# Edge stage of a ViT block: gray built in a PSUM bank, both magnitudes summed by one VectorE reduction, moments of two tiles from one operation

**Trace summary.** How to read it: one execution, slowest core, us unless ns; L and a number is a source line. 1 busy time by engine, 2 the same in 40 slices (tenths; PEclk the granted TensorE clock), 3 DMA queues, 4 the chain that set the end, 5 groups by cost and what they waited for, 6 DMA issues and landing times.

```text
span 315.2 us, 5479 instructions
## 1 busy us (share of the span) xinstructions
PE 233.4 (74%) x1840; PEld 133.6 (42%) x1840; DVE 237.5 (75%) x439; ACT 179.4 (57%) x287; POOL 206.1 (65%) x333
## 2 busy tenths in 40 slices
PE   0699669929871118988888937849778979888974
PEld 0244234404320004866666722325444635555643
DVE  4788979957668956564455278969979988988893
ACT  5446315448965650185676534657678749758840
POOL 7634843497989659985768001385889588767771
PEclk9999999969996558999999995898999979999999
DMA  6999536360099961978996300033344663854667
GB/s 201 272 264 305 187 101 201 109 226 0 34 213 225 315 114 23 224 158 192 225 192 132 70 0 3 0 67 67 69 100 103 100 145 57 176 119 105 145 156 200
DMA packets 80234, 44.07 MB, mean 140 GB/s; under 512 B 44621, under 2 KB 79821, under 8 KB 80207
## 3 DMA queue, kind: packets, MB, share of 16 engines
q1 hardware_dynamic: 80200, 43.74, 59.3%
q10 hardware_dynamic: 10, 0.03, 0.0%
HBM read 29.31 MB, written 4.49 MB: 107 GB/s over the span
## 4 chain that ended last, share of the span: by engine, by line
DVE 27%; POOL 27%; issue 16%; PE 12%; ACT 6%; DMA 5%; SPq 5%; POOLq 0%; DVEq 0%; ACTq 0%
POOL toe L734 6%; PE psum L1080 4%; POOL fr L530 3%; POOL nr L530 3%; POOL h L750 3%; DVE ptm L1580 3%; ACT img L843 2%; DMA img<-in_x_dram 2%; DMA h<-seam_rows 2%; DVE st L1395 2%; DVE toe L1576 2%; DVE z L1443 2%; POOL mixed L618 2%; PE psum L1094 2%; POOL sm L530 2%
## 5 line engine op out<-in xcount | busy, mean ns | idle before, releaser
L995 PE MATMUL psum<-mixed,bparts 128*128 128x512 f16 x288 | 66.8, 392 | 20.9 <-POOL mixed L618 20.9
L995 PEld LDWEIGHTS psum<-mixed,bparts 128*128 128x128 f16 x288 | 28.3, 100 | 57.5 <-issue 15.0
L734 POOL TENSOR_SCALAR toe<-toe,ptm 128x1024 f16<-128x1024 f32 x31 | 34.7, 1121 | 20.9 <-DVE ptm L1592 18.8
L928 ACT ACTIVATE raw<-psum,gsc 128x1024 f32<-128x1024 f32 x32 | 35.5, 1111 | 19.4 <-PE psum L1140 7.5
L1140 PE MATMUL psum<-wgT,mixed 128*128 128x512 bf16 x128 | 36.4, 411 | 10.3 <-ACT mixed L916 10.2
L1576 DVE TENSOR_TENSOR toe<-psum,raw 128x1024 f32<-128x1024 f32 x30 | 36.6, 1219 | 9.7 <-ACT raw L928 8.0
L1493 DVE SCALAR_TENSOR_TENSOR h<-psum,ksc,h 128x512 f32<-128x512 f32 x16 | 15.9, 993 | 29.2 <-PE psum L1094 29.1
L1580 DVE TENSOR_REDUCE ptm<-toe 128x1 f32<-128x1024 f32 x30 | 36.4, 1212 | 0.5
L1140 PE MATMUL psum<-wuT,mixed 128*128 128x512 bf16 x128 | 36.2, 409 | 0.0
L618 POOL TENSOR_TENSOR mixed<-gray_b,mixed 128x512 f16<-128x512 f32 x16 | 19.8, 1240 | 23.6 <-ACT mixed L807 23.4
L1159 PE MATMUL psum<-wdT,toe 128*128 128x256 f16 x256 | 33.2, 273 | 0.0
(11 more groups left out here) (232 smaller groups left out, 530.4 us busy)
## 6 DMA issues: line engine op xcount, KB each, us to landing
img<-in_x_dram SPq DMA_DIRECT2D x16, 768.0 KB, 5.8
toe<-filters SPq DMA_DIRECT2D x14, 512.0 KB, 6.5
out_dram<-h SPq DMA_DIRECT2D x32, 128.0 KB, 2.1
toe<-filters SPq DMA_DIRECT2D x14, 256.0 KB, 7.4
raw<-in_L_ffn_w_gate_dram SPq DMA_DIRECT2D x1, 1024.0 KB, 8.4
img<-in_L_ffn_w_up_dram SPq DMA_DIRECT2D x1, 1024.0 KB, 12.1
img<-in_L_ffn_w_down_dram SPq DMA_DIRECT2D x1, 1024.0 KB, 14.8
gray_b<-filters SPq DMA_DIRECT2D x2, 512.0 KB, 10.2
```

The lines of the kernel that those rows point to most:

```text
L734: pool.tensor_scalar(pq[:, n % QR, :], prod[:, n % PR, :], ptm[:, 2, n % TR:n % TR + 1], HMAGIC, op0=ALU.mult, op1=ALU.add).then_inc(s_pq, 1)
L928: nc.scalar.activation(gate[:, c % 2].rearrange("p (j n) -> p j n", j=2), psum[:, 0:2, :], ACT.Silu, scale=gsc[:, 0, bass.ds(n, 1)]).then_ ...
L995: last = T.matmul(dst, bparts[:, bp, 3 * o + dx, :], gparts[:, u % PS, gp, :, dx:dx + H], start=(dx + i == 0), stop=(dx + i == 4))
```

**Starting point.**

| | us |
|---|---|
| median of 3 runs | 318.19 (318.16 to 319.93) |
| the profiled execution, its own time | 317.05 |
| its span in the trace | 315.2 |
| TensorE matmul busy | 233.4 (74%) |
| VectorE busy | 237.5 (75%) |
| ScalarE busy | 179.4 (57%) |
| GpSimd busy | 206.1 (65%) |

**Computes.**

```python
def tok(x, scharr):                       # x (16, 3, 256, 256)
    gray = einsum('bchw,c->bhw', x, (0.2989, 0.587, 0.114))[:, None]
    edges = conv2d(gray, scharr, padding='SAME')      # two maps, 3 x 3 taps
    return sqrt(square(edges)).sum(axis=1) / 2        # |gx| + |gy|, halved

h = tok(x, scharr)                        # (16, 256, 256)
h = h + attn(layernorm(h), ...)           # y = causal convolution of each channel with K, plus D * xn
h = h + ffn(layernorm(h), w_gate, w_up, w_down)       # ternary weights, 8-bit activations
```

**Change tried.** Gray is now built up in PSUM bank 4: ScalarE writes red there, VectorE adds green in place, and then adds blue while it writes SBUF. Bank 4's other use, the transposed powers, moves to bank 7. The ScalarE magnitudes and their SBUF maps are gone; one VectorE `tensor_reduce` with absolute value reads both PSUM banks of a unit and writes `h`, and TensorE's reuse of those banks waits for it. `bn_stats` gets two tiles of 256 interleaved, so that what it keeps as moments of even and of odd elements are the moments of the two tiles; the chains then need no step that merges them. In ScalarE's loop `high_gray` comes before `red`. The filter products and the mode matrices stand one unit later.

```diff
--- before.py
+++ after.py
@@ -40,7 +40,7 @@
     GROUPS = ((0, 4), (4, 8), (8, 12), (12, 14), (14, 16))
     NG_A = len(GROUPS)
     NG_P = 3
-    CHAIN = 14
+    CHAIN = 12
     PATCH_AT = (6, 9, 13, 15, 17)
     STATS_AT = {7: ((0, 0),), 8: ((0, 1),), 10: ((1, 0),), 11: ((1, 1),), 14: ((2, 0), (2, 1)), 16: ((3, 0), (3, 1)), 17: ((4, 0), (4, 1))}
     CHAIN_AT = (8, 11, 14)
@@ -110,7 +110,7 @@
         raw = (raw0[:, :], img[:, 0:WN], img[:, WN:2 * WN])
         gray_b = sb("gray_b", [P, GS * 2 * H], fp32)
         gray = gray_b[:, :].rearrange("p (u b w) -> p u b w", u=GS, b=2)
-        maps = toe[:, (TS - 2) * BLOCKS:].rearrange("p (u o n) -> p u o n", u=2, o=2)
+        gray_bank = bank[4].rearrange("p (b w) -> p b w", b=2)
         slot32 = [toe[:, i * BLOCKS:(i + 1) * BLOCKS] for i in range(TS - 1)] + [gray_b[:, :]]
 
         toe_slot = [m.bitcast(fp16).rearrange("p (j l c e) -> p j l c e", l=P, c=CR, e=2) for m in slot32]
@@ -191,7 +191,8 @@
         bias = sb("bias", [P, S2, H], fp32)
         ksc = sb("ksc", [P, 6], fp32)
 
-        st = sb("st", [P, 2, 8, 6], fp32)
+        st = sb("st", [P, 2, UG, 6], fp32)
+        token_moments = [st[:, r].rearrange("p a (e k) -> p (a e) k", e=2) for r in range(2)]
         nr = sb("nr", [P, 3, 4, 8], fp32)
         nri = sb("nri", [P, 8], i32)
         fst = sb("fst", [P, GT, 6], fp32)
@@ -261,7 +262,6 @@
         s_ghi = sem("s_ghi")
         s_glo = sem("s_glo")
         s_edge = sem("s_edge")
-        s_abs = sem("s_abs")
         s_h = sem("s_h")
         s_st = sem("s_st")
         s_nr = sem("s_nr")
@@ -591,21 +591,14 @@
 
                 pool.wait_ge(s_st, 2 * (g + 1))
                 v, y, t, d = (nr[:, g % 3, i, :] for i in range(4))
-                me, se, mo, so = (st[:, g % 2, :, i] for i in (1, 2, 4, 5))
-                factor = (1.0 + EPS) / ZS ** 2
-                tt(v, se, so, ALU.add)
-                tt(d, me, mo, ALU.subtract)
-                tt(t, me, mo, ALU.add)
-                ts(v, v, factor / H, (EPS / ZS) ** 2, ALU.mult, ALU.add)
-                tt(d, d, d, ALU.mult)
-                ts(d, d, factor / 4, None, ALU.mult)
-                tt(v, v, d, ALU.add)
+                mean, m2 = (token_moments[g % 2][:, :, i] for i in (1, 2))
+                ts(v, m2, (1.0 + EPS) / ZS ** 2 / H, (EPS / ZS) ** 2, ALU.mult, ALU.add)
                 tt(y, v, half_power[:, :], ALU.pow)
                 tt(d, y, y, ALU.mult)
                 tt(d, d, v, ALU.mult)
                 ts(d, d, -0.5, 1.5, ALU.mult, ALU.add)
                 tt(y, y, d, ALU.mult)
-                ts(t, t, -0.5, None, ALU.mult)
+                ts(t, mean, -1.0, None, ALU.mult)
                 pool.tensor_tensor(d, t, y, op=ALU.mult).then_inc(s_nrp, 1)
 
             def clear(i):
@@ -794,9 +787,9 @@
 
             def red(u):
                 act.wait_ge(s_img[u % UG], 16 * (u // UG + 1))
-                if u >= GS:
-                    act.wait_ge(s_glo, u - GS + 1)
-                nc.scalar.activation(gray[:, u % GS], img_u[:, u % UG, :, 0, :], ACT.Copy, scale=GRAY[0] * XS).then_inc(s_red, 1)
+                if u:
+                    act.wait_ge(s_gray, u)
+                nc.scalar.activation(gray_bank, img_u[:, u % UG, :, 0, :], ACT.Copy, scale=GRAY[0] * XS).then_inc(s_red, 1)
 
             def high_gray(u):
                 act.wait_ge(s_gray, u + 1)
@@ -809,12 +802,6 @@
             def band_high():
                 act.wait_ge(s_taps32, 1)
                 nc.scalar.activation(bparts[:, 0], band[:, :, :], ACT.Copy).then_inc(s_bhi, 1)
-
-            def magnitudes(u):
-                act.wait_ge(s_edge, u + 1)
-                if u >= 2:
-                    act.wait_ge(s_h, u - 1)
-                nc.scalar.activation(maps[:, u % 2], psum[:, 2 * (u % 2):2 * (u % 2) + 2, :], ACT.Abs).then_inc(s_abs, 1)
 
             def token(u):
 
@@ -853,17 +840,15 @@
             high_gray(1)
             red(2)
             for k in range(TAIL):
-                if 1 <= k <= NU:
-                    magnitudes(k - 1)
                 if k in PATCH_AT:
                     patch(PATCH_AT.index(k))
                 if k == 1:
                     act.wait_ge(s_angle, 1)
                     nc.scalar.activation(ang[:, 3], ang[:, 2], ACT.Sin).then_inc(s_sin, 1)
+                if k + 2 < NU:
+                    high_gray(k + 2)
                 if k + 3 < NU:
                     red(k + 3)
-                if k + 2 < NU:
-                    high_gray(k + 2)
                 for u in TOKENS_AT.get(k, ()):
                     token(u)
 
@@ -987,7 +972,7 @@
                     pe.wait_ge(s_band, 1)
                 pe.wait_ge(s_glo, u + 1)
                 if u >= 2:
-                    pe.wait_ge(s_abs, u - 1)
+                    pe.wait_ge(s_h, u - 1)
                 for o in range(2):
                     dst = bank[2 * (u % 2) + o]
                     for dx in range(3):
@@ -1006,7 +991,8 @@
 
             def powers_transposed():
                 pe.wait_ge(s_pow, 1)
-                T.transpose(bank[4][:, 0:P], powers, ident32[:, :]).then_inc(s_powT, 1)
+                pe.wait_ge(s_kmax, 1)
+                T.transpose(bank[7][:, 384:512], powers, ident32[:, :]).then_inc(s_powT, 1)
 
             def weight_total(i):
 
@@ -1026,7 +1012,7 @@
 
             def largest_tap():
 
-                pe.wait_ge(s_kmax, 1)
+                pe.wait_ge(s_sw, 1)
                 T.transpose(bank[7][0:1, 0:P], ksc[:, 0:1], ident32[:, :]).then_inc(s_kmT, 1)
 
             def largest_spread():
@@ -1039,7 +1025,7 @@
                     edges(k)
                 if k == 3:
                     modes_transposed()
-                if k == 6:
+                if k == 7:
                     filter_products()
                 if k == 9:
                     powers_transposed()
@@ -1052,7 +1038,7 @@
 
                 if i == 0:
                     pe.wait_ge(s_sw, 1)
-                    pe.wait_ge(s_abs, NU - 1)
+                    pe.wait_ge(s_h, NU - 1)
                     pe.wait_ge(s_zlo, NU // 2)
                 else:
                     pe.wait_ge(s_sprod, 2 * i)
@@ -1325,10 +1311,10 @@
 
                 dve.wait_ge(s_powT, 1)
                 for lo, n, to in ((0, 2 * N, 0), (0, N, 2 * N)):
-                    ins = V.tensor_scalar(state_w[:, 0, to:to + n], bank[4][:, lo:lo + n], WS, None, ALU.mult)
+                    ins = V.tensor_scalar(state_w[:, 0, to:to + n], bank[7][:, 384 + lo:384 + lo + n], WS, None, ALU.mult)
                 link(ins)
                 for lo, n, to in ((0, 2 * N, 0), (0, N, 2 * N)):
-                    ins = V.scalar_tensor_tensor(out=state_w[:, 1, to:to + n], in0=bank[4][:, lo:lo + n], scalar=WS,
+                    ins = V.scalar_tensor_tensor(out=state_w[:, 1, to:to + n], in0=bank[7][:, 384 + lo:384 + lo + n], scalar=WS,
                                                  in1=state_w[:, 0, to:to + n], op0=ALU.mult, op1=ALU.subtract)
                 ins.then_inc(s_sw, 1)
 
@@ -1374,15 +1360,20 @@
             def to_gray(u):
                 dve.wait_ge(s_red, u + 1)
                 dst, q = gray[:, u % GS], u % UG
-                V.scalar_tensor_tensor(out=dst, in0=img_u[:, q, :, 1, :], scalar=GRAY[1] * XS, in1=dst, op0=ALU.mult, op1=ALU.add).then_inc(s_g1, 1)
+                V.scalar_tensor_tensor(out=gray_bank, in0=img_u[:, q, :, 1, :], scalar=GRAY[1] * XS, in1=gray_bank, op0=ALU.mult, op1=ALU.add)\
+                    .then_inc(s_g1, 1)
                 dve.wait_ge(s_g1, u + 1)
-                V.scalar_tensor_tensor(out=dst, in0=img_u[:, q, :, 2, :], scalar=GRAY[2] * XS, in1=dst, op0=ALU.mult, op1=ALU.add).then_inc(s_gray, 1)
+                if u >= GS:
+                    dve.wait_ge(s_glo, u - GS + 1)
+                V.scalar_tensor_tensor(out=dst, in0=img_u[:, q, :, 2, :], scalar=GRAY[2] * XS, in1=gray_bank, op0=ALU.mult, op1=ALU.add)\
+                    .then_inc(s_gray, 1)
 
             def edge_sum(u):
 
-                dve.wait_ge(s_abs, u + 1)
-                V.tensor_tensor(h[:, tokens_of(u), :].rearrange("p b w -> p (b w)"), maps[:, u % 2, 0], maps[:, u % 2, 1],
-                                op=ALU.add).then_inc(s_h, 1)
+                dve.wait_ge(s_edge, u + 1)
+                V.tensor_reduce(h[:, tokens_of(u), :].rearrange("p b w -> p (b w)"),
+                                psum[:, 2 * (u % 2):2 * (u % 2) + 2, :].rearrange("p o n -> p n o"), axis=AX.X, op=ALU.add,
+                                apply_absolute_value=True).then_inc(s_h, 1)
 
             def token_stats(g, half):
                 a, b = GROUPS[g]
@@ -1391,8 +1382,8 @@
                     dve.wait_ge(s_patch[g], 16)
                     if g >= 2:
                         dve.wait_ge(s_nrp, min(g - 1, NG_P))
-                for i in range(count * half, count * half + count):
-                    ins = V.bn_stats(st[:, g % 2, i, :], h[:, 2 * a + i, :])
+                for i in range(count // 2 * half, count // 2 * (half + 1)):
```

(16 more changed lines are left out.)

**Predicted.** The edge stage, with TensorE waiting for GpSimd's low gray behind its statistics chains, was taken to hold up everything after it. Terms 5 + 2 + 1 + 1 - 2 = 7 us off 318.2 gave 311.0 us, range 305.5 to 317.0.

**Outcome.** The edit saved 3.5% of the run time.

| | before | after |
|---|---|---|
| median, us | 318.18 (317.45 to 319.93) | 306.88 (305.96 to 308.77) |
| ratio to before | | 0.9654, 95% interval 0.9615 to 0.9693 |
| profiled execution, its own time / span, us | 317.05 / 315.2 | 305.96 / 304.1 |
| VectorE busy, us | 237.5 | 236.6 |
| ScalarE busy, us | 179.4 | 164.8 |

The account below looks back on a forecast made before the run.

Parts of the forecast that it names:

- Chains on GpSimd: Edge stage: six of fourteen steps leave each GpSimd token-statistics chain, two of three on the path; gives back 5 us.
- VectorE's extra work: Edge stage: the sum of two maps grows from 844 to an estimated 1200 ns, 5.7 us in all; charged 2 us.
- long cases of the second gray operation: VectorE in the edge stage: cases up to 1.5 us should end, as operands no longer both sit in SBUF.
- Chains on VectorE: End of the edge stage: the two last statistics chains lose five small operations each, about 2 us.
- Magnitudes off ScalarE: A 1.0 us step between TensorE and VectorE leaves every unit; about 1 us gained at the edge stage's end.
- Filter products later: TensorE in the edge stage: filter products one unit later should give 1 us of stall.
- The other side: TensorE waits for VectorE's sum before bank reuse; 0.4 us a unit plus lockstep waits eat the gain: 321 us; slower 0.10.
- The lockstep over the single gray bank: Edge stage: one gray bank ties ScalarE and VectorE together; should stay under 4 us a unit.

**Why the prediction was right in sign and range, and 4 us short.**

**The main cause.** Before, small steps of GpSimd, above all the chains of token statistics, stood in GpSimd's queue ahead of the low parts of gray that TensorE waited for. The first two chains took 8.46 and 7.69 us on the path; after the change they take 3.7 us each. TensorE's waits for the low parts, 10.0 us in all beside the one at the start (the longest, 6.06 us, behind the first chain), are gone, and the second half of the edge stage (from VectorE's eighth to its sixteenth sum of edges) shrank from 37.8 to 31.1 us, 6.7 of the 11.1 us won. Two parts of the change shorten the chains, and each alone brings most of the gain. With only the interleaved moments (eight steps instead of fourteen) the kernel took 0.977 of the time before (0.970 to 0.984); with only gray in PSUM (all fourteen steps, but faster ones, and ScalarE's new order) it took 0.976 (0.971 to 0.981). With both, and the magnitudes still on ScalarE, it took 0.967 (0.960 to 0.974), and with the whole change 0.965; the product of the two single ratios would be 0.954. In the second half of the stage either part alone brings 37.8 us to 33.1 or 33.7 us, and both together without the rest leave 33.3 us, for they remove the same wait: of the 6.06 us behind the first chain 2.4 us are left with the moments alone, 1.6 us with gray alone, and none above 0.3 us with both. What is left there goes with the magnitudes: with them off ScalarE it is 31.1 us, and VectorE then works 28.8 us of it.

**Chains on GpSimd, forecast 5 us: right mechanism, too small.** The forecast said that the chains hold back the low parts of gray, and that six steps fewer at some 0.6 us give 5 us. It put the end of the first chain at 67.5 us (it was 68.42 us) and took the 20.9 us that TensorE waits for low gray as the room for this; 10.9 us of them are the wait for the first unit, which stays. And it took the other steps as they were, but they got faster too. With the old moments and gray in PSUM, in the kernel after, the fourteen steps took 5.5 us instead of 8.46 us. A step over 128x8 elements took 0.20 to 0.25 us beside a gray operation of VectorE with one operand in PSUM, and in most cases 0.49 to 0.75 us beside a gray operation or a sum with both in SBUF, such as 0.74 us beside the sum of two SBUF maps in the very execution in which it took 0.20 us beside the gray operation. By the Trainium skill, SBUF — State Buffer, "Who interferes with whom", a VectorE instruction with two SBUF inputs contends with a GpSimd instruction that reads SBUF, whoever issues first keeps the shared pair to the end of its instruction, and `tensor_reduce` on trn2 never contends. The traces agree: the steps of 0.20 and 0.74 us stand in the places that it names, and the reduction that took over the sum, which reads PSUM alone, ran at 1186 to 1225 ns in all 16 cases, where the sum of two SBUF maps ran at 679 to 1616 ns.

**VectorE's extra work, forecast as a cost of 2 us: the step that failed.** The sum did grow as estimated, to 1216 ns (1200 ns was the estimate), 5.9 us in all. The forecast set against it that long cases of the second gray operation would end, and still charged 2 us. They ended, and the two gray operations went from 22.9 to 20.6 us. But the first half of the stage (from VectorE's second to its eighth sum) became 2.7 us shorter instead of longer. What the charge left out is that GpSimd's small filter steps get faster as well: VectorE had waited 3.1 us for their values there, and no longer waits. With gray put back into SBUF in the kernel after, this half took 32.1 us against 30.1 us, though these waits came to 0.5 us only; there VectorE itself worked 30.6 us instead of 28.4 us. So the 2 us are shown, and that they go with the gray move; how they split into waits and longer operations differs between kernels, and ScalarE's order went with gray each time. The longer sum cost nothing that shows: with gray alone moved and the old sum the half took 30.1 us, with the new sum and the old moments 30.2 us.

**How the 4 us add up.** Measured by stretches of the profiled executions, the first half gave 2.7 us, the second half 6.7 us, the way to the last chain 2.6 us, the way to the first matmul with the filter cost 1.2 us, and the rest gave 0.4 us. Against the forecast, the charge of 2 us that turned into a gain of 2.7 us is the largest difference, 4.7 us; the second half gave more than the 5 us of the chains, and two smaller differences, the filter products and the 1.2 us, go the other way. That the first difference alone is close to the whole miss (7 forecast, 11.3 measured) is chance.

**Chains on VectorE, forecast 2 us: as forecast.** The stretch from the last sum to the end of the last chain went from 17.7 to 15.1 us; with the old moments put back it was 17.3 us, so the moments are worth 2.2 us of it.

**Magnitudes off ScalarE, forecast 1 us: seen in the stage, undecided in the whole.** The forecast had this at the end of the stage. It shows in the second half: with the magnitudes put back that took 33.3 instead of 31.1 us, and two more pairs of kernels that differ by this (and by the place of the filter products) show 2.2 and 1.5 us. In the whole the ratio was 0.967 (0.960 to 0.974) against 0.965, or 0.972 by the medians, so its price lies between nothing and some 2 us.

**Filter products later, forecast 1 us: not seen.** With them put back one unit the ratio was 0.966 (0.959 to 0.973) against 0.965, and both halves of the stage were the same within 0.1 us. In the kernel after, VectorE has no wait above 0.3 us between 22 and 82 us, so a stall of TensorE there is hidden.

**The other side, 321 us.** The rival was that TensorE, which now waits for VectorE's sum before it reuses a bank, loses more than is won. TensorE did come to wait for it, but only 4.0 us in four waits, inside a stage that had become shorter. The lockstep over the single gray bank, the other fear, cost little: VectorE's waits for ScalarE's red went from 2.1 to 2.7 us.

**Against the gain.** From the last chain to the first matmul with the filter the kernel after needs 11.0 us instead of 9.8 us. The timeline of the kernel after shows the second set of state products there:

```profile
108.32 0.61 PE L1048 MATMUL psum<-zhi,state_w 128*128 128x512 f16 x1 [0.79 <-DVE img L1428]
108.72 0.63 PE L1049 MATMUL psum<-zlo,state_w 128*128 128x512 f16 x1
```

and the timeline of the kernel before the same set:

```profile
120.52 0.39 PE L1062 MATMUL psum<-zhi,state_w 128*128 128x512 f16 x1 [0.79 <-DVE img L1443]
120.74 0.38 PE L1063 MATMUL psum<-zlo,state_w 128*128 128x512 f16 x1
```

Both follow 13.4 and 13.0 us of idle TensorE and one earlier set of products at 0.61 to 0.63 us each, yet the set after runs at a granted clock of 0.50 (1.2 GHz) and the set before at 1.00 (2.4 GHz). The kernel after with the filter products put back one unit earlier had the 9.8 us. But the kernels with only the moments or only gray changed have those products early too, and needed 11.0 us, so their place does not decide it. Why is open; it is 1.2 us.

**What to carry to other kernels.**

Where a chain of small GpSimd operations stands in the queue ahead of work that others wait for, look at the length of each step and at what VectorE runs beside it: steps of 0.5 to 0.75 us among steps of 0.2 us were here a sign that VectorE read two SBUF operands, and one operand in PSUM ended it. Look for such steps on the whole path, not only in the chain that drew attention: here the filter steps gave time back too. Extra work on an engine that is busy but also waits can cost nothing, when the same change removes its waits. Parts of a change that shorten the same wait do not add up: measure each of them alone and taken back.

**What the runs showed of the hardware that was not expected.**

A GpSimd step over 128x8 elements took 0.20 us or, beside a VectorE operation with two SBUF operands of 512 elements, up to 0.75 us; the power operation took 1.66 to 1.67 us, or in some cases 2.10 to 2.16 us in kernels with gray in SBUF. VectorE suffers the other way too: steps over 128x4 elements took 1.0 to 1.1 us instead of 0.16 us while GpSimd formed the low parts of tokens (97.87 to 105.73 us before), and this stayed in the kernel after (86.33 to 93.1 us), where those steps still work on SBUF alone. `bn_stats` over 512 elements took 688 ns for two interleaved tiles, against 2 x 410 ns for two separate ones.
